# Four slots of gathered rows in both gates, a single scan and paired roots in the second gate, and four output slots in the attention sums

### What is the reference?

```python
def _res_gated_conv(x, Wk, Wq, Wv, Ws, b, src, dst, num_nodes):
    k = x @ Wk
    q = x @ Wq
    v = x @ Wv
    msg = jax.nn.sigmoid(k[dst] + q[src]) * v[src]
    agg = jax.ops.segment_sum(msg, dst, num_segments=num_nodes)
    return agg + x @ Ws + b
...
        h = _res_gated_conv(x, Wk1, Wq1, Wv1, Ws1, b1, src, dst, n)
        h = jax.nn.relu(h @ Wl1 + bl1)
        h = _res_gated_conv(h, Wk2, Wq2, Wv2, Ws2, b2, src, dst, n)
        h = jax.nn.relu(h @ Wl2 + bl2)
...
        aggr = jax.ops.segment_sum(msg_j, row, num_segments=N).reshape(N, HID)
        out = node_attr @ cen_w + cen_b + aggr
        out = ssp(out) @ out_w + out_b
        mu = jnp.mean(out, -1, keepdims=True)
        var = jnp.var(out, -1, keepdims=True)
        return (out - mu) / jnp.sqrt(var + 1e-05) * ln_g + ln_b
```

### What was edited?

In both gates the gathered rows and their indices get four slots instead of two, GpSimd gathers further ahead, and the loops go over rings of four blocks. In the second gate the two scans of 64 partitions become one of 128: the lower half spreads the block two ahead while the upper half adds up the present one. Its input and output are tiles of their own, so ScalarE copies the near half in and both halves out. The root, the reciprocal and the mask product there are taken for two blocks at once, in every second block. In the attention sums the finished rows and the row numbers for their scatter get four slots.

```diff
@@ -1866,17 +1866,17 @@
-        ends = [ph.sb(f"ends{s}", [P, G, P + 2]) for s in (0, 1)]
+        ends = [ph.sb(f"ends{s}", [P, G, P + 2]) for s in range(4)]
-        src_i = [ph.sb(f"src_i{s}", [P, G], I32) for s in (0, 1)]
+        src_i = [ph.sb(f"src_i{s}", [P, G], I32) for s in range(4)]
-        gathered, near_in, near_same, far_same, stored = ([ph.sem(f"{n}{s}") for s in (0, 1)] for n in (
-            "gathered", "near_in", "near_same", "far_same", "stored"))
+        gathered, near_in = ([ph.sem(f"{n}{s}") for s in range(4)] for n in ("gathered", "near_in"))
+        near_same, far_same, stored = ([ph.sem(f"{n}{s}") for s in (0, 1)] for n in ("near_same", "far_same", "stored"))
...
-            def rows_of(n, s):
-                pool.wait_ge(indexed, n + 1)
-                if not fresh(n):
-                    pool.wait_ge(turned, n - 1)
-                    pool.wait_ge(located, n - 1)
...
+            def rows_of(t):
+                if not t.inside(BLOCKS):
+                    return
+                pool.wait_ge(indexed, t.n + 1)
+                if not t.fresh(4):
+                    pool.wait_ge(turned, t.n - 3)
+                    pool.wait_ge(located, t.n - 3)
...
+            def step(t):
+                rows_of(t.ahead(5))
...
-            def step(n, i, s, first, last):
-                if there(n + 2, BLOCKS):
-                    copy(*ahead(n, i, s, 2))
-                    open_gate(*ahead(n, i, s, 2))
-                if there(n + 3, BLOCKS):
-                    locate(*ahead(n, i, s, 3))
-                if there(n + 5, BLOCKS):
-                    index(*ahead(n, i, s, 5))
...
+            def step(t):
+                index(t.ahead(6))
+                locate(t.ahead(2))
+                copy(t.ahead(2))
+                open_gate(t.ahead(2))
...
+    NEAR, FAR = slice(0, D), slice(D, P)
+    AHEAD = 2
-        ends = [ph.sb(f"ends{s}", [P, G, P]) for s in (0, 1)]
+        ends = [ph.sb(f"ends{s}", [P, G, P]) for s in range(4)]
+        ends_t = [ph.sb(f"ends_t{s}", [P, BLOCK]) for s in range(4)]
+        same, given, run = ([ph.sb(f"{n}{s}", [P, BLOCK]) for s in (0, 1)] for n in ("same", "given", "run"))
+        v, out = ([ph.sb(f"{n}{s}", [P, G, D]) for s in range(4)] for n in ("v", "out"))
+        var, root, rstd = (ph.sb(n, [P, 2 * G]) for n in ("var", "root", "rstd"))
...
-            def spread_near(n, i, s):
-
-                dve.wait_ge(turned, n + 1)
-                dve.wait_ge(same_in[s], 16 * (i + 1))
-                if not fresh(n, 1):
-                    dve.wait_ge(spread, n)
-                if not fresh(n):
-                    dve.wait_ge(mixed, n - 1)
-                before = 0.0 if fresh(n, 1) else ends_t[1 - s][0:D, BLOCK - 1:BLOCK]
-                nc.vector.tensor_tensor_scan(ends_t[s][0:D, :], same[s][0:D, :], turn_b[s][0:D, :], before, ALU.mult,
-                                             ALU.add).then_inc(spread, 1)
-
...
+            def weigh(t):
+                if not t.inside(BLOCKS):
+                    return
+                s = t.slot(2)
+                dve.wait_ge(gated, t.n + 1)
+                nc.vector.tensor_tensor(given[s][FAR, :], gate[s][FAR, :], gate_b[s][FAR, :], ALU.mult).then_inc(paid, 1)
+
+            def scan(t):
+
+                s, near = t.slot(2), t.ahead(AHEAD)
+                if near.inside(BLOCKS):
+                    dve.wait_ge(near_given, near.n + 1)
+                    dve.wait_ge(near_same[s], 16 * (near.use(2) + 1))
+                    if not near.fresh(2):
+                        dve.wait_ge(near_kept, near.n - 1)
+                if t.inside(BLOCKS):
+                    dve.wait_ge(paid, t.n + 1)
+                    dve.wait_ge(far_same[s], 16 * (t.use(2) + 1))
+                    if not t.fresh(2):
+                        dve.wait_ge(sums_kept, t.n - 1)
+                if not near.inside(BLOCKS) and not t.inside(BLOCKS):
+                    return
+                part = slice(0 if near.inside(BLOCKS) else D, P if t.inside(BLOCKS) else D)
+                if not near.fresh(1):
+                    dve.wait_ge(scanned, near.n)
+                before = 0.0 if near.fresh(1) else run[1 - s][part, BLOCK - 1:BLOCK]
+                nc.vector.tensor_tensor_scan(run[s][part, :], same[s][part, :], given[s][part, :], before, ALU.mult, ALU.add
+                                             ).then_inc(scanned, 1)
+
...
+            def scale_two(t):
+
+                if not t.inside(BLOCKS):
+                    return
+                steps.turn(t.use(2))
+                dve.wait_ge(rooted, t.use(2) + 1)
                 steps.then(nc.vector.reciprocal(rstd[:], root[:]))
                 hold(dve, ph.passed)
-                steps.then(nc.vector.tensor_tensor(rstd[:], rstd[:], st["is_tail"][:, bass.ds(n * G, G)], ALU.mult))
-                nc.vector.tensor_tensor(out[s][:], v[s][:], bcast(rstd[:], D), ALU.mult).then_inc(finished, 1)
+                steps.then(nc.vector.tensor_tensor(rstd[:], rstd[:], st["is_tail"][:, bass.ds(t.n * G, 2 * G)], ALU.mult))
+                for k in (0, 1):
+                    b = t.ahead(k)
+                    if not b.fresh(4):
+                        dve.wait_ge(stored[b.s], 16 * b.i)
+                    nc.vector.tensor_tensor(out[b.s][:], v[b.s][:], bcast(rstd[:, k * G:(k + 1) * G], D), ALU.mult
+                                            ).then_inc(finished, 1)
                 steps.end()
 
-            def step(n, i, s, first, last):
-                more = there(n + 1, BLOCKS)
-                if not fresh(n, 1):
-                    reduce(n - 1, 1 - s)
-                if more:
-                    spread_near(*ahead(n, i, s, 1))
-                add(n, i, s)
-                if not fresh(n, 1):
-                    scale(n - 1, i + s - 1, 1 - s)
-                centre_rows(n, s)
-                if more:
-                    weigh(*ahead(n, i, s, 1))
-                    add_up(*ahead(n, i, s, 1))
-
+            def step(t):
+                weigh(t)
+                scan(t)
+                reduce(t.ahead(-2))
+                add(t.ahead(-1))
+                if t.slot(2) == 1:
+                    scale_two(t.ahead(-3))
+                centre_rows(t.ahead(-1))
...
+            def give(t):
+
+                if not t.inside(BLOCKS):
+                    return
+                act.wait_ge(turned, t.n + 1)
+                if not t.fresh(2):
+                    act.wait_ge(scanned, t.n - 1)
+                nc.scalar.activation(given[t.slot(2)][NEAR, :], turn_b[t.slot(2)][NEAR, :], ACT.Copy).then_inc(near_given, 1)
+                if not t.fresh(4):
+                    act.wait_ge(mixed, t.n - 3)
+                nc.scalar.activation(ends_t[t.s][FAR, :], turn_b[t.slot(2)][FAR, :], ACT.Copy).then_inc(far_copied, 1)
+
+            def keep_near(t):
+
+                if not t.inside(BLOCKS):
+                    return
+                act.wait_ge(scanned, t.n + 1)
+                nc.scalar.activation(ends_t[t.s][NEAR, :], run[t.slot(2)][NEAR, :], ACT.Copy).then_inc(near_kept, 1)
+
+            def keep_sums(t):
+
+                if not t.inside(BLOCKS):
+                    return
+                act.wait_ge(scanned, t.n + AHEAD + 1)
+                act.wait_ge(produced, t.n + 1)
+                nc.scalar.activation(ends_t[t.s][FAR, :], run[t.slot(2)][FAR, :], ACT.Copy).then_inc(sums_kept, 1)
+
...
+            def take_roots(t):
+
+                if not t.inside(BLOCKS):
+                    return
+                act.wait_ge(reduced, t.n + 2)
+                if not t.fresh(2):
+                    act.wait_ge(finished, t.n)
                 nc.scalar.activation(root[:], var[:], ACT.Sqrt, scale=1.0 / D, bias=st["eps"][:]).then_inc(rooted, 1)
 
-            def step(n, i, s, first, last):
-                more = there(n + 1, BLOCKS)
-                if there(n + 2, BLOCKS):
-                    index(*ahead(n, i, s, 2))
-                if more:
-                    copy(*ahead(n, i, s, 1))
-                if not fresh(n, 1):
-                    take_root(n - 1)
-                if more:
-                    open_gate(*ahead(n, i, s, 1))
-                squares(n, i, s)
-
-            for s in (0, 1):
-                index(s, 0, s)
-            copy(0, 0, 0)
-            open_gate(0, 0, 0)
-            over_pairs(act, BLOCKS, step)
-            take_root(BLOCKS - 1)
+            def step(t):
+                index(t.ahead(7))
+                give(t.ahead(AHEAD))
+                if t.slot(2) == 1:
+                    take_roots(t.ahead(-3))
+                keep_near(t.ahead(AHEAD))
+                keep_sums(t)
+                open_gate(t.ahead(1))
+                squares(t.ahead(-1))
+
...
+            def step(t):
+                mix(t.ahead(-1))
+                produce(t.ahead(1))
+                turn(t.ahead(3))
...
@@ -2931,7 +2998,8 @@
```

(221 more changed lines are left out.)

386 lines of the change are left out of this document (152 added, 234 removed).

### Where does the old version spend its time?

How to read it: one execution, slowest core, us unless ns; L and a number is a source line. 1 busy time by engine, 2 the same in 40 slices (tenths; PEclk the granted TensorE clock), 3 DMA queues, 4 the chain that set the end, 5 groups by cost and what they waited for, 6 DMA issues and landing times. The chain is left out here.

```text
span 8246.3 us, 107745 instructions
## 1 busy us (share of the span) xinstructions
PE 4162.5 (50%) x17071; PEld 2938.0 (36%) x17071; DVE 5414.0 (66%) x10345; ACT 3836.2 (47%) x9961; POOL 5164.6 (63%) x5069
## 2 busy tenths in 40 slices
PE   1000767771455556666665664555555577722222
PEld 1000555551333334434444443232232455522222
DVE  5112888887699856678878886666666666633333
ACT  0001666661699922256656665666665444411110
POOL 0674777775776166655557775666666555577777
PEclk9999887885677756655557776666666778755555
DMA  1122444441344344444445553111111355522222
GB/s 42 21 24 43 142 144 147 147 149 48 110 128 133 100 97 104 101 102 107 107 105 139 137 137 87 46 48 46 47 47 46 109 176 171 170 67 61 59 57 54
DMA packets 939840, 784.59 MB, mean 95 GB/s; under 512 B 537276, under 2 KB 684973, under 8 KB 939415
## 3 DMA queue, kind: packets, MB, share of 16 engines
q1 hardware_dynamic: 782968, 603.04, 24.8%
q0 software_dynamic: 156800, 180.84, 10.6%
HBM read 499.87 MB, written 294.03 MB: 96 GB/s over the span
## 5 line engine op out<-in xcount | busy, mean ns | idle before, releaser
L1007 POOL DMA_INDIRECT ab_two<-att_rows,ab_pair_i x392 | 464.6, 1185 | 405.3 <-issue 222.5
L1007 POOL DMA_INDIRECT sa_ends<-x_tab,sa_src_i x392 | 396.9, 1012 | 351.6 <-ACT sa_src_i L3521 254.5
L1007 POOL DMA_INDIRECT gb_ends<-h_tab,gb_src_i x392 | 414.7, 1058 | 318.5 <-ACT gb_src_i L999 212.1
L1007 POOL DMA_INDIRECT ga_ends<-x_tab,ga_src_i x392 | 421.7, 1076 | 224.8 <-ACT ga_src_i L2019 120.7
L1007 POOL DMA_INDIRECT ka_two<-pairs,ka_pair_i x392 | 370.0, 944 | 285.4 <-ACT ka_pair_i L748 171.6
L1618 POOL DMA_INDIRECT x_tab<-mb_run,mb_put_i x392 | 400.5, 1022 | 210.5 <-issue 95.3
L1007 POOL DMA_INDIRECT aa_ends<-x_tab,aa_src_i x392 | 394.0, 1005 | 168.2 <-issue 100.2
L3003 POOL DMA_INDIRECT x_tab<-ab_out,ab_put_i x392 | 406.4, 1037 | 140.1 <-issue 139.8
L1007 POOL DMA_INDIRECT ma_ends<-in_x,ma_dst_i x392 | 411.9, 1051 | 119.5 <-issue 111.0
L3867 PE MATMUL bank<-ident,sb_pay 128*65 128x128 f32 x392 | 109.5, 435 | 740.5 <-DVE sb_pay L3754 740.5
L1007 POOL DMA_INDIRECT ma_ends<-in_x,ma_src_i x392 | 392.3, 1001 | 134.8 <-issue 127.2
(11 more groups left out here) (608 smaller groups left out, 16638.4 us busy)
## 6 DMA issues: line engine op xcount, KB each, us to landing
att_rows<-aa_term SPq DMA_DIRECT2D x98, 268.0 KB
x_tab<-ma_wide SPq DMA_DIRECT2D x98, 264.0 KB
ma_xn<-in_x SPq DMA_DIRECT2D x98, 256.0 KB
h_tab<-ma_h_out SPq DMA_DIRECT2D x98, 256.0 KB
x_tab<-ma_z_out SPq DMA_DIRECT2D x98, 256.0 KB
mb_l_x<-x_tab SPq DMA_DIRECT2D x98, 256.0 KB, 2.9
mb_l_res<-x_tab SPq DMA_DIRECT2D x98, 256.0 KB
x_tab<-mb_l_out SPq DMA_DIRECT2D x98, 256.0 KB, 2.1
```

The lines of the kernel that those rows point to most:

```text
L1007: nc.gpsimd.indirect_dma_start(dst, None, table, bass.IndirectOffsetOnAxis(ap=index[:, q:q + 1], axis=0)).then_inc(sem, 16)
```

### How fast was the old version?

| | value |
|---|---|
| median of 3 runs | 8247.72 us (8242.58 to 8255.86) |
| profiled execution | 8248.95 us, span 8246.3 us |
| busy over the span | DVE 66%, POOL 63%, PE 50%, ACT 47% |

### What was predicted before the run?

It took GpSimd to bound the first gate, a ScalarE-VectorE ring the second, and a gather-to-freeing-copy ring the attention sums. Savings of 92 + 78 + 95 = 265 us take 8247.7 to about 7983 us, range 7880 to 8090.

### What happened to the run time?

Faster: a run takes 4.7% less time than it did.

The changed kernel takes 7856.01 us (median, 7853.34 to 7863.51), against 8247.06 us before: a ratio of 0.9526, 95% interval 0.951 to 0.9543.

What follows compares the result with a forecast made beforehand.

Steps and rivals of the forecast that it cites:

- two rings: Second gate and attention sums: chains of work and waits forecast at 6.5 us and about 13.0 us a block.
- that new ring: Attention sums: gathers, landing, ScalarE's ordered work, freeing copy, next gathers; about 13.0 us a block, saving about 95 us.
- the 13.0: Attention sums: forecast block time in us with four slots, from 14.0, saving 1.0 us a block.
- ScalarE's 4.9 us: Attention sums: ScalarE's further ordered work after the gathers land, before the copy that lets the next gathers start.
- The 8.19 us: Attention sums: stretch from the gathers' start at 5711.71 to their landing at 5719.90.
- Second gate: Second changed stage: block of 7.35 us forecast to fall to 6.5 us on average, saving about 78 us.
- the ring of ScalarE and VectorE: Second gate's new limit: scan, copies, sigmoid, squares, next copy in, scan; 6.5 us a block on average.
- the 7.8: Second gate: forecast us for a block with roots, against 5.0 us for one without.
- First gate: First changed stage: GpSimd runs freely with four slots, 5.3 to 5.5 us a block from 6.4, saving about 92 us.
- The 0.26 us: First gate: gap assumed beside each 1.07 us in GpSimd's four-part block of 5.3 to 5.5 us.
- The stages add up: Whole kernel: three stages of 98 blocks run one after the other, so gains of 92, 78 and 95 us sum to 265.
- The rival: Second gate's ring lengthens to 9.5 us a block (+210 us), other stages save 50 us each: 8360 us; slower 0.03.

### Why the prediction missed: right stages and rings, two rings sized too long

The kernel became 391 us faster (8247.06 to 7856.01 us); 265 us were forecast, from 92 us in the first gate, 78 us in the second gate and 95 us in the attention sums. A ring is here a chain of work and waits that leads back to its own start one block later; its length is the time of a block.

**Main cause: the attention sums lost a wait for a scatter that stood in the ring of the gathers.** The stage fell from 1420.9 to 1226.3 us, 194.6 us, half of the outcome; with this part of the change alone the kernel went from 8264.12 to 8072.83 us. The kernel before, one block (start, duration, engine, line):

```profile
5716.94 0.95 POOL L1007 DMA_INDIRECT ab_two<-att_rows,ab_pair_i  x1 [0.30 <-issue]
...
5721.12 0.42 ACT L2415 ACTIVATE ab_n_square<-ab_y 128x256 f32<-128x256 f32 x1 [1.02 <-DVE ab_y L2410]
...
5722.25 0.98 POOL L3003 DMA_INDIRECT x_tab<-ab_out,ab_put_i  x1 [0.31 <-issue]
...
5724.16 0.60 ACT L3209 ACTIVATE ab_both<-bank 128x512 f32<-128x512 f32 x1
5724.67 0.16 DVE L3132 TENSOR_TENSOR ab_put_i<-ab_res,near_off 128x4 int32<-128x4 f32 x1 [3.58 <-DMA x_tab<-ab_out,ab_put_i]
...
5724.95 0.42 ACT L3193 ACTIVATE ab_res<-ab_two 128x260 f32<-128x260 f32 x1 [0.19 <-DVE ab_put_i L3132]
...
5726.22 1.35 POOL L1007 DMA_INDIRECT ab_two<-att_rows,ab_pair_i  x1 [2.99 <-issue]
```

This block ran in series: four gathers from 5711.71 (6.18 us), four scatters (0.30 + 5.04 us), 1.44 us of landing, VectorE's write of the row numbers and ScalarE's copy that frees the gather's slot (0.70 us), and 0.85 us until the next gathers: 14.5 us, where the mean of 80 blocks is 14.1. VectorE stood 3.58 us of it waiting. With four slots for the row numbers the scatters run beside the ring, which has these lengths, means of some 80 blocks in us:

| stretch | before | after |
|---|---|---|
| four gathers with their gaps | 5.72 | 5.08 |
| landing of the last | 1.97 | 1.96 |
| ScalarE, from its index to the end of the freeing copy | 5.54 | 4.04 |
| until the next gathers | 0.91 | 0.90 |
| block | 14.1 | 12.0 |

With four slots for the row numbers alone the stage took 1227.6 us, the same as with four for the finished rows as well. A ScalarE operation put inside this ring lengthened the stage by 57.1 us, as much as it added to ScalarE's busy time (56.6 us); one put outside it added 48 us of busy time and lengthened the stage by 1.0 us.

**The step that failed: the length of that new ring.** The forecast named the ring rightly, and set it at 13.0 us; measured are 12.0. The terms it gave were 8.19 us from first gather to landing, 4.9 us of ScalarE ahead of the freeing copy and 0.85 us. They add up to 13.9 us, and to 14.4 with the copy's own 0.42 us, so the 13.0 was not their sum: by its own terms the change would have saved next to nothing, and that 13.0 came nearer to the truth was luck. The terms are too long because they were read off a trace in which the removed wait still stood.
- ScalarE's 4.9 us held a wait of 1.0 us for centred rows (a block's values less their mean) from VectorE. VectorE was late with them because it had waited for a scatter in the block before: from the write of the row numbers at 5710.15 to the centred rows at 5721.09 it worked with no gap over 0.41 us. So the scatter delayed ScalarE twice, and of the direct wait only 0.19 us was left to see. With the wait gone, ScalarE's squares follow its index at once: the 4.9 us became 3.7, and 4.04 with the copy.
- The 8.19 us were those of a block with a long first gather (1.91 us); the mean is 7.69. After the change it is 7.04: the first of four gathers took 1.44 us in the mean before and 0.99 after, the third 1.45 and 0.95, the second 0.97 and 1.17. The first started beside VectorE's 128x512 scan, and now starts when that scan is over. Over the stage the mean gather fell from 1185 to 1017 ns and the mean scatter rose from 1037 to 1153 ns, but scatters are no longer in the ring.

**Second gate: mechanism right, the step with roots oversized.** The forecast saw the ring of ScalarE and VectorE and set 5.0 us for a block without roots and 7.8 us for one with them, 6.5 us on average. Measured are 4.94, 6.78 and 5.86 us. The block without roots was right. How the 7.8 was added up isn't on record; a table load placed behind the sum of squares that the root needs would account for the 1.0 us too much. In the trace the load starts at 3707.44 us while the sum ends at 3708.48: it runs beside the scan, and only the root itself waits. In a run with the same second gate but the root taken in every block again, one load in four did wait for the sum, and such a step took 7.41 us from scan to scan, the others 6.05 to 6.81 us:

```profile
3799.17 1.28 DVE L2242 TENSOR_TENSOR_SCAN gb_run<-gb_same,gb_run,gb_given 128x512 f32<-128x512 f32 x1 [0.82 <-ACT gb_given L2321]
...
3800.86 1.28 ACT L2366 ACT_TABLE_LOAD   x1 [1.60 <-DVE gb_var L2273]
...
3806.58 1.29 DVE L2242 TENSOR_TENSOR_SCAN gb_run<-gb_same,gb_run,gb_given 128x512 f32<-128x512 f32 x1 [0.33 <-ACT gb_given L2321]
```

The stage gave 135.1 us instead of 78. In that run it took 686.5 us, where it took 605.9 with paired roots, so the pairing is worth 81 us of it. The other 54 us are the single scan, the deeper slots and the new order, and perhaps TensorE's clock, which was granted at 0.50 in this stage before and at 0.64 after; no run separates them. The Trainium skill (ScalarE: Activation LUTs, What ACT_TABLE_LOAD costs) gives about 1283 ns for a load and a drain of about 1380 ns for each switch. The trace agrees with the first, 1283 ns. It shows no drain: the root starts 0.02 us after the load ends, and the load back to the sigmoid's table starts as the copy ahead of it ends. The measurement decides: two switches cost 2.57 us.

**First gate: right, by the trace.** GpSimd was forecast to run freely at 5.3 to 5.5 us a block; it runs at 5.6 us, with 1.10 us for a gather and 0.30 us between two, and the stage gave 80.7 us of the forecast's 92. The 0.26 us taken for a gap was 0.30. No run changed this gate alone.

**The stages add up: nearly.** The untouched first part of sage took 19.6 us longer than in the profile of the kernel before (774.6 against 755.0 us), at a granted clock of 0.78 instead of 0.81 with the same instructions. It took 770 to 778 us in the profiles of all six experiments too, those with only one stage changed among them. Against the kernel before on the same chip, the attention-sums change alone saved 191 us where its stage gave 193, and the second gate alone 118 us where its stage gave 135; each of these savings is known to about 15 us either way. Whether the changes caused the longer stage, or the one profiled execution of the kernel before had a short stage, stays open: the kernel before was profiled once, and its other times lie up to 17 us apart by the medians of different chips.

**The rival didn't come.** The way to be slower was a second gate at 9.5 us a block, through ScalarE's three more copies, with 50 us saved in each of the other stages. Those copies are there (0.58 to 0.63 us each), but with half of the table loads gone ScalarE's busy time in the stage rose only from 448 to 470 us, and a block takes 5.86 us. The other two stages saved 81 and 195 us.

### What carries over to other kernels?

When a wait goes away, write down the new ring with every stretch measured free of that wait: a stretch of another engine that was read while the wait stood often holds its echo, here 1.0 us of 4.9. Then check that the terms add up to the figure used. Where a slot of a small index tile is written by an engine that also feeds the next gathers, give it the depth first: four slots for 128x4 row numbers gave all of 193 us, the large tiles beside it nothing. In this kernel it paid to take functions from two activation tables for two blocks at once although ScalarE had idle time (448 us busy of 736): what counted was their place between two scans.

### What was not expected of the hardware?

- A table load of ScalarE need not wait for the data of the instruction that it serves: in all 49 root steps it started before the variance was ready, mostly 1.0 us before. With roots in every block one load in four did wait (28.7 us over 72 loads, for the variance). What decides between the two isn't shown.
- The time of an indirect DMA on GpSimd depends on what VectorE does as it starts. In the second gate of the kernel before, two scans of one shape alternate; one reads both inputs from SBUF (`gb_same`, `gb_pay`), the other reads one of them from a PSUM bank:

```profile
3911.21 1.28 DVE L2223 TENSOR_TENSOR_SCAN gb_ends_t<-gb_same,gb_carry,gb_pay 64x512 f32<-64x512 f32 x1
...
3911.88 1.38 POOL L1007 DMA_INDIRECT gb_ends<-h_tab,gb_src_i  x1 [2.48 <-ACT gb_src_i L999]
...
3913.17 1.27 DVE L2207 TENSOR_TENSOR_SCAN gb_ends_t<-gb_same,gb_ends_t,bank 64x512 f32<-64x512 f32 x1
...
3913.57 0.95 POOL L1007 DMA_INDIRECT gb_ends<-h_tab,gb_src_i  x1 [0.30 <-issue]
```

All 95 gathers that start beside the first scan end 0.76 to 0.78 us after it does, and take 1.10 to 1.44 us; the 93 that start beside the second take 0.95 to 0.96 us. In the changed kernel's gates, gathers that start in the first 0.1 us of a scan with both inputs in SBUF take 0.95 us all the same: there GpSimd was in time. The 1.91 us gather of the attention sums is one of the first kind, beside the scan of `ab_fade` and `ab_rise`. The Trainium skill (SBUF — State Buffer, SBUF: two separate sides) says that VectorE and GpSimd share a port pair, and that a VectorE operation with two SBUF inputs holds it for its whole length against a GpSimd operation that reads SBUF. The rows here fit that. No run moved an operand of a scan, so the cause rests on this comparison.
